# Gated delta rule with an MLP: the place of one state product, and where q's norm term is added

**Trace summary.** The page is one execution under the profiler, slowest core; times in us unless marked ns, Lnnn a source line. Parts: engine busy times, 40 slices in busy tenths (PEclk is TensorE's granted clock), DMA queues, the critical chain, the costliest instruction groups (busy, mean ns, idle before and its releaser), DMA issues.

```text
span 2730.0 us, 71108 instructions
## 1 busy us (share of the span) xinstructions
PE 2636.8 (97%) x23972; PEld 2308.8 (85%) x23972; DVE 2244.3 (82%) x4904; ACT 2248.2 (82%) x7476; POOL 2019.0 (74%) x1823
## 2 busy tenths in 40 slices
PE   5899999999999999999999999999999999987998
PEld 4688888888888888888888888888888888876786
DVE  6788888888888888888888888888888888875353
ACT  4688888888888888888888888888888888876675
POOL 3477787787787777787777877877877777765564
PEclk8999999999999999999999999999999999998999
DMA  6222222222222222222221222222222223210010
GB/s 221 84 94 102 73 102 94 81 94 97 77 104 82 84 102 78 97 96 80 93 104 71 104 94 73 102 90 85 96 84 88 104 72 126 95 51 32 21 42 32
DMA packets 77957, 238.82 MB, mean 87 GB/s; under 512 B 8480, under 2 KB 23712, under 8 KB 61472
## 3 DMA queue, kind: packets, MB, share of 16 engines
q1 hardware_dynamic: 77600, 234.26, 24.3%
HBM read 221.12 MB, written 13.11 MB: 86 GB/s over the span
## 4 chain that ended last, share of the span: by engine, by line
PE 90%; DVE 4%; issue 2%; ACT 2%; POOL 1%; DMA 0%; DVEq 0%; SPq 0%; ACTq 0%; POOLq 0%
PE pj L1331 26%; PE pj L1486 9%; PE tr L1338 9%; PE g L1378 8%; PE st L1440 5%; PE op L1460 4%; PE op L1461 4%; PE st L1470 4%; PE st L1447 3%; PE g L1513 2%; PE bk L1399 2%; PE bk L1410 2%; PE bk L1413 2%; PE pj L1513 1%; PE bk L1430 1%
## 5 line engine op out<-in xcount | busy, mean ns | idle before, releaser
L996 DVE SCALAR_TENSOR_TENSOR conv<-pj,cw,conv 128x511 f32<-128x511 f32 (+2 forms) x1152 | 847.5, 745 | 51.2 <-ACT conv L687 37.3
L1331 PE MATMUL pj<-xt,w_hi 128*128 128x512 f32 x2048 | 686.3, 417 | 7.0 <-issue 7.0
L494 POOL TENSOR_TENSOR kq<-kq,cum 128x512 f32<-128x512 f32 x256 | 441.5, 1744 | 0.0
L1331 PE MATMUL pj<-xt,w_lo 128*128 128x512 f32 x1024 | 404.9, 395 | 0.0
L523 POOL TENSOR_TENSOR inv<-inv,x 128x512 f32<-128x512 f32 x128 | 148.1, 1157 | 344.9 <-ACT inv L746 344.9
L1331 PEld LDWEIGHTS pj<-xt,w_hi 128*128 128x128 f32 x2048 | 349.5, 191 | 53.2 <-issue 7.1
L687 ACT ACTIVATE conv<-pj,cw 128x512 f32<-128x512 f32 x384 | 266.1, 693 | 124.7 <-PE pj L1331 114.8
L1073 DVE TENSOR_TENSOR y<-bk,mask 128x256 f16<-128x256 f32 x512 | 216.5, 423 | 176.3 <-PE bk L1399 170.0
L530 POOL TENSOR_TENSOR attn<-attn,part 128x512 f32<-128x512 f32 x256 | 326.8, 1277 | 3.1 <-ACT part L769 3.1
L706 ACT ACTIVATE squares_out<-tr 128x128 bf16<-128x128 f32 x1024 | 273.6, 299 | 46.2 <-PE tr L1338 46.2
L1486 PE MATMUL pj<-wo,yt 128*128 128x256 f32 x1024 | 285.7, 402 | 0.8 <-DVE yt L1126 0.8
(11 more groups left out here) (265 smaller groups left out, 7889.7 us busy)
## 6 DMA issues: line engine op xcount, KB each, us to landing
xt<-xt_scratch SPq DMA_DIRECT2D x126, 1024.0 KB, 4.8
decay<-decay_scratch SPq DMA_DIRECT2D x128, 256.0 KB, 5.3
cum<-cumdecay_scratch SPq DMA_DIRECT2D x128, 256.0 KB, 5.5
w_raw<-in_w_heads SPq DMA_DIRECT2D x16, 512.0 KB, 7.1
xt_scratch<-xt SPq DMA_DIRECT2D x8, 512.0 KB, 4.6
x_in<-in_x SPq DMA_DIRECT2D x8, 512.0 KB, 4.0
out<-kq SPq DMA_DIRECT2D x16, 256.0 KB, 2.3
kq<-in_x SPq DMA_DIRECT2D x6, 512.0 KB, 5.6
```

Source lines behind the costliest of these rows:

```text
L494: last = nc.gpsimd.tensor_tensor(part, part, of(cum, p)[:, :], ALU.mult)
L996: nc.vector.scalar_tensor_tensor(out=conv[:, i, j:SEQ], in0=pj[:, i % 2, 0:SEQ - j], scalar=cw[:, i, p // NSEQ, TAPS - 1 - j:TAPS - j], in ...
L1331: last = nc.tensor.matmul(pj[:, i % 2, :], w[:, kt, cols], x_[:, kt, :], start=(n == 0), stop=(n == 3 * KT - 1))
```

**Timings so far.**

| | before |
|---|---|
| time, median of 3 runs | 2731.98 us (2730.87 to 2734.3) |
| the profiled execution | 2731.75 us, span 2730.0 us |
| TensorE matmul, weight load | 2636.8 us (97%), 2308.8 us (85%) |
| VectorE | 2244.3 us (82%) |
| ScalarE | 2248.2 us (82%) |
| GpSimd | 2019.0 us (74%) |
| granted TensorE clock, mean | 0.988 |

**Computes.**

```python
q, k = _l2norm(q), _l2norm(k)          # t * rsqrt(sum(t * t) + 1e-6)
def step(M, inp):
    q_t, k_t, v_t, b_t, g_t = inp      # q_t times 128 ** -0.5
    M = M * exp(g_t)
    Mk = k_t @ M
    M = M + outer(k_t, (v_t - Mk) * b_t)
    o_t = q_t @ M
    return M, o_t
out = out * rsqrt(mean(out * out) + 1e-6) * norm_w * silu(z)
out = out @ Wout
```

**Change tried.** Four edits. On TensorE `from_state_k(1)` is moved in front of `project(Z)`. On VectorE `q_norm` is dropped; `out_sums` takes q's sum of squares itself, times 1e-6 x 128 x 128, and adds the output's sum of squares undivided. The missing 1/128 is made up for by a factor sqrt(128) on the norm's weight `nw`, one more instruction before the passes. On VectorE `rhs(1)` is moved in front of `decay_qk`. `k2` has four buffers for two, since `out_sums` reads it three passes later, and the wait of `norms` goes with that.

```diff
-    k2 = [buf(ctx, f"k2{i}", [P, 2, CH]) for i in range(2)]
+    k2 = [buf(ctx, f"k2{i}", [P, 2, CH]) for i in range(4)]
-    q2 = [buf(ctx, f"q2{i}", [P, CH]) for i in range(4)]
...
             dve.wait_ge(consts_in, 7 * DMA)
+            then(nc.vector.tensor_scalar(nw[:, :], nw[:, :], math.sqrt(P), None, ALU.mult))
...
-                    wait(dve, kn_ready, p - 1)
+                    wait(dve, kn_ready, p - 3)
...
-            def q_norm(p):
-                if real(p):
-                    wait(dve, k2_ready, p + 1)
-                    wait(dve, oms_ready, p - 3)
-                    nc.vector.scalar_tensor_tensor(out=of(q2, p)[:, :], in0=of(k2, p)[:, 1, :], scalar=EPS * P,
-                                                   in1=of(k2, p)[:, 1, :], op0=ALU.mult, op1=ALU.min).then_inc(q2_ready, 1)
...
             def out_sums(p):
                 if real(p):
                     wait(dve, so_ready, p + 1)
-                    wait(dve, q2_ready, p + 1)
+                    wait(dve, k2_ready, p + 1)
                     wait(dve, oc_ready, p)
-                    nc.vector.scalar_tensor_tensor(out=oms[:, :], in0=so[:, :], scalar=1.0 / P, in1=of(q2, p)[:, :],
+                    nc.vector.scalar_tensor_tensor(out=oms[:, :], in0=of(k2, p)[:, 1, :], scalar=EPS * P * P, in1=so[:, :],
                                                    op0=ALU.mult, op1=ALU.add).then_inc(oms_ready, 1)
...
                 state_scale(a - 1)
                 state(0, a - 3)
                 rhs(0, a - 2)
-                q_norm(a - 1)
+                rhs(1, a - 3)
                 decay_qk(a - 1)
-                rhs(1, a - 3)
                 mask_level(4, a - 2)
...
                 state_update(0, a - 3)
                 tx_level(3, a - 2)
                 turn_v(a - 1)
+                from_state_k(1, a - 3)
                 project(Z, a - 1)
                 fill(0, a)
-                from_state_k(1, a - 3)
                 z_level(4, a - 2)
                 turn_o(a - 4)
                 solve(1, a - 3)
```

More of the change, by code:

```diff
@@ L171, in delta_heads @@
     sums_q, sums_k, k_tok_ready, v_tok_ready = (sem(s) for s in ("sums_q", "sums_k", "k_tok_ready", "v_tok_ready"))
-    k2_ready, k2_inv, f_ready, kn_ready, q2_ready = (sem(s) for s in (
-        "k2_ready", "k2_inv", "f_ready", "kn_ready", "q2_ready"))
+    k2_ready, k2_inv, f_ready, kn_ready = (sem(s) for s in ("k2_ready", "k2_inv", "f_ready", "kn_ready"))
     kts_ready, ks_ready = sem("kts_ready"), sem("ks_ready")
```

**Forecast.** TensorE, busy 97% of the span, was taken to bound the kernel; 31 us of new stall less 24 us removed made it some 7 us slower: 2739 us, 2714 to 2747 in 8 of 10 cases.

**Effect.** Run time went up by 0.93%.

The kernel takes 2756.82 us (median of 4 runs, 2754.89 to 2760.45) against 2731.51 us for the kernel before (now also 4 runs): a ratio of 1.0093, 95% interval 1.0077 to 1.0108. It is slower by 25.3 us. The granted TensorE clock is 0.988 in both profiles.

A forecast was written before the change was run, and what follows sets the result against it.

The forecast's parts named there:

- the product would wait 0.24 us for the copy: TensorE, product with the first state before Z: starts about 1499.82 instead of 1499.58, a new stall, 31 us over 128 passes.
- the wait at `solve(1)`: TensorE's weight load waiting for VectorE's r of chunk 1: 0.19 us each, 24.7 us over 132 waits, should go whole.
- hardly any other stall of TensorE ends on VectorE: TensorE's queue: the ground for calling VectorE's saved microsecond otherwise slack; no further term entered the sum.
- The way to the other side in the forecast: VectorE's saving carries into the next pass, copy some 0.24 us earlier: about 2708 us; faster by over 0.2% had chance 0.27.
- VectorE's saved time was called slack: VectorE: apart from the wait for r, its saved microsecond was to gain nothing; the state's copy should not come earlier.

**Why the kernel became slower, and where the forecast missed.**

The cause is the place of the key product of chunk 1 on TensorE. In front of the six matmuls of the projection Z it asks for the first state before VectorE has copied it. Each pass then stalls some 0.23 us, 29.2 us in all by the profile. With the product moved two matmuls into Z, and nothing else changed, the kernel fell from 2756.8 to 2726.8 us, 5 us under the kernel before. With the move in front of Z alone, and VectorE's work as before, it took 2757.3 us.

Point by point:

- The forecast said that the product would wait 0.24 us for the copy, 31 us in all, because the copy hangs on TensorE's own earlier products and a freer VectorE wouldn't bring it forward. That held: the copy began 0.31 us after the load of `turn_v` (the transposes ahead of the product), against 0.30 in the kernel before, and TensorE's weight loads stood idle for 0.22 us ahead of the product in the pass read. The stretch around the product and Z grew a little more, by 0.28 us. With the product inside Z, where it did not wait, that stretch was still 0.03 to 0.04 us longer than before.
- The forecast said that the wait at `solve(1)`, where TensorE waits for VectorE's r, would go whole, about 24 us, since r would be formed over a microsecond earlier. It did go: 24.7 us became 2.4. An earlier r was not needed for that. With TensorE's move alone r ended as late as before (2.68 us after the load of `turn_v`, before 2.72), and the wait was down to 2.8 us all the same: the new stall ahead of it brings TensorE to `solve(1)` after 2.85 us, when r is there.
- All of this was set down as a gain of the whole kernel, on the ground that hardly any other stall of TensorE ends on VectorE. **This is the step that failed.** The 0.19 us gained at `solve(1)` ran into the next wait: the output projection's first half, `out_project(0)`, needs the gated output, and VectorE can form that only when `turn_o`, the transposes of the output, is done. From the load of `turn_o` to that of `out_project(0)` this chain takes 1.50 us in the kernel after (1517.71 to 1519.21). In the kernel before, 1.58 us passed there on TensorE, stall included. So only 0.08 of the 0.19 us could be won in this order, and 0.11 us per pass, some 14 us, came back as a gap. With `out_project(0)` behind the next state product the kernel took 2738.8 us, 18 less than 2756.8. The trace before already showed how close that wait was: the gated output ended at 1502.16 + 0.74 = 1502.90 and the load of `out_project(0)` began at 1502.96. These 0.06 us are about the hand-over of 0.05 us that the forecast had read from r's end to the load of `solve(1)`, so nothing was left to win there without an earlier gated output.
- The sum then reads 36 - 24 + 14 = 26 us instead of 31 - 24 = 7, with 0.28, 0.19 and 0.11 us over 128 passes. The forecast had the direction, by the right mechanism at the product. Of the 19 us between the two sums 14 are the term put at nothing and 5 the larger stretch around the product; with the 5 alone, 2744 us, the time would have been inside the range up to 2747.
- The way to the other side in the forecast, a copy that comes early enough so that only the removed stall counts and the time is about 2708 us, was not what the changed kernel did. With the product inside Z and `out_project(0)` later the kernel took 2708.6 us: the removed stall is worth what was forecast, but only with both new waits out of the way. (The two changes of order that this took happen to cancel, at 0.03 us each per pass.)
- VectorE's saved time was called slack. That held for the product in front of Z: with TensorE's move alone, and q's norm term still in place, the time was 2757.3 us against 2756.8. It need not hold with the product inside Z. There TensorE comes to `solve(1)` 2.62 us after the load of `turn_v`, earlier than r ended with VectorE's old order (2.68), so without VectorE's edits a part of the old wait might come back; that was not tried.

What the gated output waited for last can be read from the traces. Before, it followed the level mask in VectorE's queue by 0.33 us from start to start, in the kernel after by 0.47, so there it waits for something else. It starts at 1518.41, 0.70 us behind the load of `turn_o`. The products of `turn_o` end, as modelled, 0.05 us earlier (1517.73 + 0.63 = 1518.36), but by its record so does the mask (1517.94 + 0.42). With the product inside Z the mask began 0.34 us after the load of `turn_o` instead of 0.23, and the gated output still started at 0.70, while the mask ran on for 0.05 us by its record (1500.24 and 1500.29). So it waits for `turn_o`, not for the mask.

**What to carry to other kernels.**

A stall taken out of a saturated in-order queue is worth only the distance to the next wait behind it. For each later instruction with an operand from another engine, read how long before its start that operand was ready: an operand that ends just ahead of the load that reads it leaves nothing to win there, though no wait is listed. Moving a consumer earlier pays only up to the moment when its operand is ready; inside a run of independent matmuls there can be a place between the two, and here two matmuls of 0.23 us decided over 30 us. Compare passes from load to load rather than adding up listed waits, which gave 41 us where 25 were measured.

**What the runs showed of the hardware.**

VectorE's norm term, 128x4 elements, took 147 ns at least and 999 ns in the median. In the pass shown it began at 1499.95 and ended at 1500.95, while GpSimd's multiplication of b ran from 1499.72 to 1500.94: it ended when GpSimd was done. The first chunk's r stands right ahead of it in VectorE's queue and also reads only SBUF. Before (L1103) and after (L1095), as duration in ns, min, median and max:

```profile
L1103 DVE SCALAR_TENSOR_TENSOR r<-v_tok,kn,zeros x128: 336/344/1220, 98.0 to 2496.1; 128x128 f32<-128x128 f32 x128
```

```profile
L1095 DVE SCALAR_TENSOR_TENSOR r<-v_tok,kn,zeros x128: 336/1203/1216, 98.7 to 2520.8; 128x128 f32<-128x128 f32 x128
```

r starts within 0.03 us of the same multiplication in nearly every pass and takes either some 0.34 or some 1.2 us. Before, r was long in 33 passes of 128, with a short norm term behind it, and the norm term in 93 others. After, r was long in 66 passes, and in 36 to 41 in the three kernels that also lack the norm term but have the product or `out_project(0)` elsewhere. So the two medians differ because 66 is just over half of 128, and that dropping the norm term makes r long is not shown. What decides between long and short was not tested. The Trainium skill, "SBUF — State Buffer", section "SBUF: two separate sides", says that VectorE and GpSimd share a pair of ports under an exclusive lock, which a VectorE instruction with two SBUF inputs takes part in against a GpSimd instruction that reads SBUF, and that the loser is blocked for the whole instruction. The trace agrees, with 999 ns beside 147.

The other surprise is the load that is not drawn forward. The f16 loads behind Z's matmuls start after 0.27 us of idle time, as those behind the six matmuls of the projection Q did before (34.4 us over 127 times, then 68.8 over 254 with both), while the f32 load that followed Z in the old order began as Z's last matmul started, at 1500.85. The matmuls still follow each other within 0.24 us, and with 69.2 us of this idle time the kernel with the product inside Z was faster than the kernel before. The Trainium skill, "TensorE: Matmul & The Clock Gate", section "Step-by-step: what each phase is for", says that TensorE can pull weight loads ahead of matmuls in flight. The f32 load here agrees; the f16 load behind a 512-column matmul was not pulled ahead, and why wasn't tested.
